# First attention: 16 value rows transferred ahead of the prefetches, and scores of two heads as 32-row products on different row groups

**Trace summary.** One profiled execution on the slowest core, in us unless ns is written; L12 is line 12 of the kernel. 1 busy time (PEld: TensorE's weight loads), 2 busy tenths in 40 slices (PEclk: granted clock), 3 DMA queues, 4 the chain that ended last, 5 costly groups with the idle time before them and its releaser, 6 DMA issues. The chain is left out here.

```text
span 410.8 us, 6170 instructions; the slowest of 8 cores (400.0 to 410.8 us)
## 1 busy us (share of the span) xinstructions
PE 357.6 (87%) x2095; PEld 274.7 (67%) x2095; DVE 271.6 (66%) x634; ACT 202.0 (49%) x695; POOL 122.7 (30%) x149
## 2 busy tenths in 40 slices
PE   6899839886987999889999999999887878699996
PEld 5324424452455766778788878888776667699974
DVE  1677915979975785876866587667546169598610
ACT  1126611792573683966756676565434162286400
POOL 1034470559203463432222323223022066200000
PEclk9699968996999999999999999999998999699999
DMA  6989940000000001900531030103079162000001
GB/s 166 307 236 269 187 79 0 2 2 0 1 2 1 2 1 34 253 22 0 145 113 52 2 103 2 51 2 102 4 203 319 79 187 89 0 2 2 1 3 43
DMA packets 17171, 31.48 MB, mean 77 GB/s; under 512 B 4722, under 2 KB 5234, under 8 KB 17140
## 3 DMA queue, kind: packets, MB, share of 16 engines
q1 hardware_dynamic: 16372, 30.13, 26.2%
q10 hardware_dynamic: 768, 0.95, 1.0%
HBM read 30.56 MB, written 0.46 MB: 76 GB/s over the span
## 5 line engine op out<-in xcount | busy, mean ns | idle before, releaser
L932 POOL TENSOR_TENSOR a_msq<-a_msq,a_eps 125x4 f32<-125x4 f32 (+1 forms) x32 | 13.1, 411 | 95.1 <-ACT a_squares L959 95.0
L959 ACT ACTIVATE a_squares<-a_proj 125x128 bf16<-125x128 f32 (+1 forms) x112 | 29.7, 292 | 10.5 <-PE a_proj L1294 10.4
L934 POOL TENSOR_TENSOR a_root<-a_msq,neg_half 125x4 f32<-125x4 f32 (+1 forms) x32 | 33.8, 1057 | 2.5
L652 PEld LDWEIGHTS a_pt<-ident,a_probs 112*125 112x125 f32 x96 | 14.3, 194 | 24.8 <-DVE a_probs L563 21.5
L1135 DVE TENSOR_TENSOR a_probsT_lo<-a_pt,a_probsT_hi 125x336 fp32r<-125x336 f32 x31 | 15.5, 500 | 22.5 <-ACT a_probsT_hi L990 22.5
L990 ACT ACTIVATE a_probsT_hi<-a_pt 125x336 fp32r<-125x336 f32 x31 | 14.5, 469 | 28.9 <-PE a_m L1294 23.5
L652 PE MATMUL a_pt<-ident,a_probs 112*125 112x112 f32 x96 | 17.6, 294 | 9.6 <-DVE a_probs L563 6.7
L1104 DVE TENSOR_TENSOR a_kn<-a_proj,a_root 125x512 f32<-125x512 f32 (+1 forms) x28 | 19.3, 689 | 8.8 <-POOL a_root L934 8.7
L959 ACT ACTIVATION_READ_ACCUMULATOR a_squares<-a_proj 125x1 f32 (+1 forms) x112 | 24.8, 224 | 0.0
L562 DVE TENSOR_SCALAR a_probs<-a_probs,a_rsum 112x359 f32<-112x359 f32 x32 | 21.7, 677 | 1.1
L981 ACT ACTIVATE a_probs<-a_s,a_nmax 112x375 f32<-112x375 f32 x32 | 19.1, 596 | 4.0 <-DVE a_nmax L1123 4.0
(11 more groups left out here) (398 smaller groups left out, 1162.4 us busy)
## 6 DMA issues: line engine op xcount, KB each, us to landing
pre_wq_loaded<-in_L_xattn_Wq SPq DMA_DIRECT2D x4, 1024.0 KB, 11.9
a_wo_loaded<-in_L_xattn_Wo SPq DMA_DIRECT2D x4, 1024.0 KB, 9.1
pre_late_w_gate_loaded<-in_L_ffn_W_gate SPq DMA_DIRECT2D x1, 2752.0 KB, 16.0
pre_late_w_up_loaded<-in_L_ffn_W_up SPq DMA_DIRECT2D x1, 2752.0 KB, 22.9
f_w_down_loaded<-in_L_ffn_W_down SPq DMA_DIRECT2D x1, 2560.0 KB, 10.9
pre_wk_loaded<-in_L_xattn_Wk SPq DMA_DIRECT2D x4, 512.0 KB, 8.9
a_wv<-in_L_xattn_Wv SPq DMA_DIRECT2D x4, 512.0 KB, 5.2
a_wq<-in_L_xattn_Wq SPq DMA_DIRECT2D x1, 1024.0 KB, 13.5
```

Of the source, the lines that this page charges most:

```text
L652: ins = pe.transpose(ptbank[0:KR, t * S:(t + 1) * S], probs[:, h % 4, t * KR:(t + 1) * KR], ident[0:S, 0:S])
L934: pool.tensor_tensor(root[0:rows, m % 4, :], msq[0:rows, m % 4, :], neg_half[0:rows, :].broadcast_to([rows, G]), ALU.pow).then_inc(roots, 1)
L959: ins = act.activation(squares[0:rows, m % 4, cols], unit_bank(m)[0:rows, cols], ACT.Square, scale=SCALE, accum_out=msq[0:rows, m % 4, j:j ...
```

**Old kernel.**

| | before |
|---|---|
| time, median of 3 runs | 412.37 us (411.6 to 413.19) |
| span of the profiled execution, slowest core (core 5) | 410.8 us |
| spans of the 8 cores in it | 400.0 to 410.8 us |
| busy: PE, VectorE, ScalarE, GpSimd | 87%, 66%, 49%, 30% |
| first value product (L667) of the first attention | at 58.9 us |
| last value product of the first attention | at 125.3 us |
| DMA | 31.48 MB, busy share 0.98 from 30 to 48 us |

**Reference program.**

```python
q = _ln((x @ Wq + bq).reshape(b, s1, H, HD), qn_w, qn_b)        # x normalised, 112 x 512
k = _ln(y_main @ Wk + bk, kn_w, kn_b); v = y_main @ Wv + bv      # 359 rows
kv_dca = (y_dca @ Wkv_dca + bkv_dca).reshape(b, DCA, 2, H, HD)   # 16 rows
k_dca, v_dca = _ln(kv_dca[:, :, 0], kn_dca_w, kn_dca_b), kv_dca[:, :, 1]
ctx = _attn(qT, k, v) + _attn(qT, k_dca, v_dca)                  # softmax(q k / sqrt(32)) v, per head
x = x + ctx @ Wo + bo
```

**Modification.** On SyncE the two transfers of vd go ahead of the loads for the later stages, with the wait for vd that they need. The queries are no longer spread by GpSimd: ScalarE and VectorE write them straight into qT, one copy for each chunk. A score product takes only the 32 rows of its head, of the queries and of the keys, and the products of two heads are issued one behind the other, at every second head; the wait for the exponentials is for one head more.

```diff
@@ sync
+            sp.wait_ge(d_raw, 2)
+            for b in range(B):
+                sp.dma_start(vals[KR - ND:KR, b, KT - 1, :], vd[b * ND:(b + 1) * ND, :]).then_inc(vd_patch, 16)
             load_selection(sp, A, pre)
             for g in range(2):
                 load_attention1_kq(sp, A, pre, g, None, 0)
...
             load_expert_adapters(sp, A, pre)
-            sp.wait_ge(d_raw, 2)
-            for b in range(B):
-                sp.dma_start(vals[KR - ND:KR, b, KT - 1, :], vd[b * ND:(b + 1) * ND, :]).then_inc(vd_patch, 16)
             sp.wait_ge(vd_patch, 16 * B)
@@ gpsimd
-            pool.memset(head_rows[:, :], 0.0).then_inc(set_up, 1)
...
-            def queries(c, b):
-                pool.wait_ge(q_affine, b * NG + c + 1)
-                pool.tensor_tensor(qT[:, G * c:G * c + G, :], q_all[:, c % 2, :].unsqueeze(1).broadcast_to([P, G, S]),
-                                   head_rows[:, :].unsqueeze(2).broadcast_to([P, G, S]), ALU.mult).then_inc(q_ready, 1)
...
-            for c in range(NG):
-                queries(c, 0)
...
-                    if ahead and h >= 12:
-                        queries(h - 12, b + 1)
@@ scalar
-                act.wait_ge(q_ready, b * NG + c - 1)
-                act.activation(q_all[:, c % 2, :], chunk_bank(c, b)[:, KV:KV + S], ACT.Identity, bias=qb, scale=qw).then_inc(q_affine, 1)
+                act.activation(qT[:, c, :], chunk_bank(c, b)[:, KV:KV + S], ACT.Identity, bias=qb, scale=qw).then_inc(q_ready, 1)
@@ vector
-                if c >= 2:
-                    dve.wait_ge(q_ready, c - 1)
-                dve.tensor_scalar(q_all[:, c % 2, :], chunk_bank(c, 0)[:, KV:KV + S], qw, qb, ALU.mult, ALU.add).then_inc(q_affine, 1)
+                dve.tensor_scalar(qT[:, c, :], chunk_bank(c, 0)[:, KV:KV + S], qw, qb, ALU.mult, ALU.add).then_inc(q_ready, 1)
@@ tensor
-            def score(h, n, b):
+            def score_pair(h, n, b):
                 if n == 2:
-                    pe.wait_ge(q_affine, NG)
-                    pe.wait_ge(d_kdt, 1)
+                    pe.wait_ge(q_ready, NG)
...
                 if n >= 4:
-                    pe.wait_ge(exps, n - 3)
+                    pe.wait_ge(exps, n - 2)
...
-                pe.matmul(scores_bank(n)[0:S, 0:KV], qT[:, h, :], keysT[:, h // G, :], start=True, stop=True).then_inc(scores, 1)
+                for j in range(2):
+                    its = slice(HD0 * ((h + j) % G), HD0 * ((h + j) % G) + HD0)
+                    pe.matmul(scores_bank(n + j)[0:S, 0:KV], qT[its, h // G, :], keysT[its, h // G, :], start=True, stop=True).then_inc(scores, 1)
...
-                    if n + 2 < B * H:
-                        score((h + 2) % H, n + 2, (n + 2) // H)
+                    if h % 2 == 0 and n + 2 < B * H:
+                        score_pair((h + 2) % H, n + 2, (n + 2) // H)
```

More of the change, by code:

```diff
@@ L165, in phase_attention0 @@
         qw, qb, kw, kb, dw, db = (columns[:, i:i + 1] for i in range(6))
-        head_rows = sb("head_rows", [P, G])
-        q_all = sb("q_all", [P, 2, S])
         dcaT = sb("dcaT", [P, CT, DR])
@@ L174, in phase_attention0 @@
         raw_d, sq_d, kn_d = raw[0:DR, :], sq[0:DR, 0, :], raw[0:DR, :]
-        keysT, qT = sb("keysT", [P, NG, KV]), sb("qT", [P, H, S])
+        keysT, qT = sb("keysT", [P, NG, KV]), sb("qT", [P, NG, S])
         vals = sb("vals", [KR, B, KT, D])
@@ L188, in phase_attention0 @@
             "first_in", "w_k", "w_q", "w_d", "w_v", "w_o"))
-        vd_patch, set_up, params_late = sem("vd_patch"), sem("set_up"), sem("params_late")
+        vd_patch, params_late = sem("vd_patch"), sem("params_late")
         wk_centred, inverted, kq_hi, kq_split = sem("wk_centred"), sem("inverted"), sem("kq_hi"), sem("kq_split")
@@ L193, in phase_attention0 @@
         centred, squared, msqs, rooted, normed = (sem(n) for n in ("centred", "squared", "msqs", "rooted", "normed"))
-        keys_ready, q_affine, q_ready = sem("keys_ready"), sem("q_affine"), sem("q_ready")
+        keys_ready, q_ready = sem("keys_ready"), sem("q_ready")
         maxes, exps, rsums, pnorms = sem("maxes"), sem("exps"), sem("rsums"), sem("pnorms")
@@ L626, in chunk @@
                 if b or c >= 2:
-                    pe.wait_ge(q_affine, b * NG + c - (0 if b else 1))
+                    pe.wait_ge(q_ready, b * NG + c - (0 if b else 1))
                 bank_ = chunk_bank(c, b)
@@ L706, in _ @@
             pe.wait_ge(normed, LAST_ROWS + 1)
-            pe.wait_ge(q_affine, NG - 1)
+            pe.wait_ge(q_ready, NG - 1)
             for g in range(NG):
@@ L711, in _ @@
             pe.wait_ge(d_raw, 2)
-            for n in range(2):
-                score(n, n, 0)
+            score_pair(0, 0, 0)
             for b in range(B):
```

**After the run.** New time over old: 1.0114, so slower.

| | before | after |
|---|---|---|
| time, median | 412.25 us | 417.44 us (415.52 to 417.87, 4 runs) |
| ratio, 95% interval | | 1.0114 (1.0084 to 1.0144): slower by about 1.1% |
| span of the profiled execution, slowest core | 410.8 us (core 5) | 415.3 us (core 0) |
| spans of the 8 cores | 400.0 to 410.8 us | 411.9 to 415.3 us |
| mean granted clock by core | 0.957 to 0.975 | 0.930 to 0.937 |

The first value product came 4.7 us earlier, the last 4.9 us later; the stretch between them grew from 66.4 to 76.0 us. From the last value product to the end of the span there are 285 us in both kernels, so all of the difference arose in the first attention.

The account below looks back on a forecast made before the run. The prediction took TensorE in the first of four stages to be held by one transfer, the value rows issued behind SyncE's prefetches. Its sum was 412.4 - 10 (transfer) - 1 (query products) = 401.5 us, range 397 to 406 us.

Parts of the forecast that it names:

- The transfer: First value product, first stage: removes the 6.8 us wait and 3 us of slow clock, about 10 us.
- The score products: TensorE in the heads: narrow products save under half a microsecond per pair, but TensorE waits for VectorE: counted as nothing.
- The splits: GpSimd's splits start earlier; one of 4.50 us stretched a VectorE scaling to 3.96 us; cost moved, not changed.
- The pairs: Stricter wait for exponentials, half a microsecond in each of 16 pairs, counted only in the slower case.
- The slower case: Splits meeting the second sequence's projections stall VectorE and drop the clock, plus pairs' wait: 415 us; slower has chance 0.04.
- GpSimd's query products: Eight of about 0.9 us on GpSimd, slowing VectorE a little and gating the first scores; removing them gains 1 us.

**Why the prediction was wrong.**

**The outcome.** The forecast was 401.5 us, 397 to 406 (its terms, 412.4 - 10 - 1, make 401.4); the kernel took 417.44 us against 412.25 us. The main cause is the score part of the change: with the early transfer alone the time was 403.9 us, so the narrow products, the pairs and the new place of GpSimd's splits together cost 13.5 us, more than the transfer gained. The loss arose among the heads of the first sequence: from the first to the third value product (each for four heads) the eight cores took 30.7 to 31.1 us, against 20.6 us with the early transfer alone. Two things did it.

- GpSimd's weight splits now run among these heads and hold VectorE, which was busy for 9.93 us of 10 from 76 to 86 us. From the second to the third value product the kernel took 15.3 to 15.4 us on every core, and as long with 128-row products in it; with the splits held back it took 8.4 to 9.5 us, with the early transfer alone 6.7 us.
- TensorE ran at its lower clock level (1.2 GHz) in one stretch of 30.7 us on every core, until the long output products came; in all 37.5 to 42.2 us on the eight cores, against 6.8 to 17.1 us before. So the heads behind the splits gave nothing back: from the third to the fifth value product there are no splits any more, and it still took 24.3 to 24.6 us, where the early transfer alone took 24.1 to 24.3 us with the splits in it. With 128-row products five cores took 21.9 to 22.0 us there, the other three 23.3 to 25.5 us.

No single edit carries the loss. Added to the early transfer one after another: 403.9 us, with pairs of 128-row products 411.0, with 32 rows and the queries written straight 414.2, with the early splits 417.4. In another order: 403.9, with 32 rows alone 421.0, with pairs and the queries written straight 414.2, with the early splits 417.4. So what the rows cost depends on what stands beside them, from 17 us to 3 or less.

**The transfer: right.** The prediction said that the 6.8 us wait of the first value product and the slow clock behind it lie on the path of all later heads and are worth about 10 us. Moved alone, the transfer gave 403.9 us against 411.3 us (ratio 0.9793, 0.9753 to 0.9832), about 8.5 us by the ratio. The prefetches cost TensorE no clock in their later place: 1.00 at a DMA share of 0.98.

**The score products: the first step that failed.** The prediction said that the narrow products save TensorE under half a microsecond per pair and that, since TensorE waits for VectorE in the heads, this is worth nothing. Taken by itself the saving is there, and somewhat larger: a pair took 0.89 us in place of 1.42 to 1.51 us. But the step took TensorE's speed as given. With the 32 rows put into the kernel with the early transfer, and nothing else, the time went from 403.9 to 421.0 us: TensorE stood at half clock in one stretch of 30.7 to 34.1 us on every core, where 128 rows left 3.4 to 6.8 us in all. In that stretch TensorE (10.00 us busy of 10, twice), and no longer VectorE (3.96 and 6.89 us), set the pace of the heads. In the changed kernel the rows are a smaller part: with 128 rows put back in it, it took 418.8 us (the first value product came 2.2 to 4.0 us later by that edit's own cost), though no stretch at half clock was then longer than 13.7 us.

How the rows do it is less clear than how long the clock stays low. The changed kernel lost its clock behind a wait of 1.97 us on all eight cores, but with 128-row products the same wait lost it on five of the eight. And 32 rows don't always keep it low: with the splits held back it came back within 7 us on six cores.

On packing, the Trainium skill ("TensorE: Matmul & The Clock Gate", section on packing small matmuls) says that products on different row groups overlap almost wholly. The trace agrees: the four products of two heads took 0.89 us, the two of one head alone 0.88 us. The same page of the Trainium skill says, in its section on the clock gate, that the gate follows how busy the engine has been. The 10.00 us busy of 10 at a clock of 0.50, with 32-row products among the work, show that the busy time of the profile doesn't foretell it.

**The splits: the second step that failed.** The prediction took the cost of GpSimd's splits as moved, not changed. They met a worse place: a VectorE scaling of normally 0.23 us took 4.48 us beside a split of 4.50 us, and TensorE then waited 4.6 us. That one engine is held for as long as the other's instruction runs is what the Trainium skill states ("SBUF — State Buffer", section on the two separate sides) of the port pair that the two share, for those modes of VectorE that use it. The two durations agree; which mode ran isn't shown. Holding the splits back to their old place brought only 2 to 3 us (414.2 us): some 6 us were gained from the first to the third value product and 1 to 6 us lost again from the third to the fifth, with the long stretch at half clock still there on the slowest core.

**The pairs: not priced.** The prediction named the stricter wait only in its slower case, at half a microsecond per pair. Pairs with 128 rows and the early transfer took 411.0 us, 7 us more than without pairs. The visible part is the 0.63 us for which every second set of transposes waits for its bank.

**The other side.** The slower case, 415 us with a lost clock, had the right sign and nearly the right time, and got a chance of 0.04. It put the loss on the splits stalling VectorE among these heads, on a lost clock and on the pairs' wait, and all three are in the traces; what it missed is that the narrow products lengthen the time at half clock. GpSimd's query products, forecast at 1 us, were not measured alone.

**What stays open.** Why fewer rows keep the clock low for longer isn't shown, nor why the same wait loses it on some cores and not on others. The changed kernel's loss isn't an exact sum: rows, pairs and splits overlap (32 rows alone cost more than the whole score part did). Undoing both the rows and the splits' place in the changed kernel wasn't tried; the nearest is the early transfer with pairs of 128-row products, 411.0 us, in which GpSimd still makes the query products.

**What to carry to other kernels.**

Before products are made narrower on an engine that has time to spare, ask what keeps that engine's clock up, and read the granted clock by stretch: narrower products can cost more than they save, far away from where they stand. A busy engine at half clock looks like a healthy one in the busy share; compare the duration of one and the same product in two stretches. Read it on every core: here the slowest core told another story of the same wait than five of the others. When a change has several parts, time each alone and also take each out of the whole: here the transfer gained 2% and the score part lost 2% or more, and no single edit, taken out of the whole, gave the loss back.

**What the runs showed of the hardware.**

- With 32-row score products among transposes and value products, TensorE stayed at 1.2 GHz for 20 us at 10.00 us busy of 10; the level rose during eight products of 128 rows and 512 columns (5.25 to 6.31 us for what takes 3.60 us at full clock). With 128-row score products and early splits it rose without those, and no stretch was longer than 13.7 us. With 32 rows and the splits held back it rose without those on six of eight cores, within 7 us.
- A wait of 1.97 to 1.98 us behind VectorE was followed by half clock on all eight cores with 32-row products, and on five of eight with 128-row products.
- At full clock a lone head's score took 0.88 us with 32 rows and mostly 0.79 us with 128 (0.88 us right behind value products); two heads on different row groups took 0.89 us together. At half clock 32 rows took 1.59 us, for one head or for two.
